# An attention-and-experts kernel: the second expert layer's sum of results taken into the third attention tile by tile, that attention's first queries by tiles, and the context summary moved behind the third expert layer

## The chip, the cores and the metric

One core of a Trainium2 chip runs the whole program in one launch. The metric is device time in microseconds, the median of several runs. A core has TensorE (PE: matmuls and transposes, PEld: its weight loads), VectorE (DVE), ScalarE (ACT), GpSimd (POOL) and SyncE (SP, which here only issues DMAs); each runs its own instructions in order, and they wait for one another on semaphores.

## The reference

A stack of four blocks, each a cross-attention of another kind and a feed-forward part, over x of 32 x 64 tokens with 256 features and a context of the same shape:

```python
x = x + tanh(g_xattn[0]) * _L0_xattn_ref(_layernorm(x), ctx_2048, mask)
x = x + tanh(g_ffn[0])   * _L0_ffn_ref(_layernorm(x), ...)        # 8 experts, 2 per token
x = x + tanh(g_xattn[1]) * _L1_xattn_ref(_layernorm(x), ctx_2048, ...)
x = x + tanh(g_ffn[1])   * _L1_ffn_ref(_layernorm(x), ...)        # 8 ternary experts, 2 per token
x = x + tanh(g_xattn[2]) * _L2_xattn_ref(_layernorm(x), ctx_2048, ctx_2048, ...)  # 32 heads, 8 groups
x = x + tanh(g_ffn[2])   * _L2_ffn_ref(_layernorm(x), ...)        # 7 experts, 3 per token
x = x + tanh(g_xattn[3]) * _L3_xattn_ref(_layernorm(x), ctx_2048, ...)            # context summary
x = x + tanh(g_ffn[3])   * _L3_ffn_ref(_layernorm(x), ...)        # one ternary layer for all
```

The change touches the line ends of the fourth to seventh of these. In `_L1_ffn_ref` a token's output is the sum of its two experts' results, each times its share. In `_L2_xattn_ref` queries come from the normalised x, keys and values from the context; scores by head, softmax, weighted values, an output matrix and a bias. In `_L3_xattn_ref` a decaying scan over the context, averaged over its steps, gives one row per batch entry (the summary, which depends on the context and weights alone); the row is added to the normalised x and normalised again.

## The kernel before

x stays in SBUF as `X`, 16 tiles of 128 tokens (2 batch entries each) by 256 features. Eight makers, one per sublayer, each write the instructions of the five engines; an engine runs its parts of sublayer after sublayer. The count `done` tells that a sublayer has finished a tile.

**Second expert layer** (`layer1_experts`). Tokens are sorted by expert into 39 tiles. Each is gathered by an indirect DMA, goes through up, square and down matmuls, and is scattered to DRAM. SP then reads the results back in five pieces of tiles (0 to 1, 2 to 4, 5 to 7, 8 to 11, 12 to 15; `sync_combine`, L988; the last piece reuses the room of the first and waits until tile 3 is summed), and VectorE adds them to X (`vector_combine`): two multiply-adds a tile (L1000) and the BN stats of the sum (`next_stat`, L223), staggered over the tiles, and only then are all tiles announced in `done`. During the loop of the 39 tiles SP also reads the weights and the context for the summary of the fourth attention (L2083), and the third attention's weights and first four context tiles (`layer2_early`).

**Third attention** (`layer2_attention`). VectorE first aggregates the statistics of all 16 tiles (`vector_means`, L243), GpSimd makes reciprocal deviations from them by fours (L247, L249), and VectorE normalises tiles 0 and 1 into `xn` (L269). TensorE has meanwhile turned the weights and the first context tiles into keys and values; GpSimd spreads the keys by group (`keys`, L2517). Then TensorE and ScalarE compute the context summary (`tensor_summary`, from L2618; `scalar_summary`, to L2608), whose one row per batch entry rests in `router_rows["f0"]` until the fourth attention. Then come the transposes of xn tiles 0 and 1 (`tensor_tokens`, L2705), the queries (`tensor_queries`, L2728), the first scores (L2743), and the loop.

The loop has 64 units of half a batch entry each; eight units (4 batch entries, two tiles) are a part, and an engine's steps are written out by hand for the unit x: VectorE takes the row maximum of a unit's scores (L2662) and subtracts it (L2666), ScalarE exponentiates (L2583) and copies the transposed probabilities (L2586), TensorE transposes them (L2784), multiplies by the values (L2777) and computes the scores three units ahead. Every fourth unit a tile's readout is scaled (L2672, L2674), turned, multiplied by the output matrix (L2806) and added to X (L2680, L223). At the start of a part VectorE normalises the two tiles of the next one (L269); GpSimd adds the bias to two tiles (L2509), spreads the next keys (L2517) and splits one seventh of the third expert layer's weights (L2911, L2915). VectorE's, ScalarE's and TensorE's loops are a written-out first round of 16 units, a hardware loop over the middle, and a written-out end (`over_units`). TensorE issues in order: a step that waits holds all later ones.

**Third expert layer** (`layer2_experts`). 54 tiles through gather, up (L3208), SiLU, down (L3232) and scatter, with VectorE, ScalarE and TensorE in lock step; at its head SP reads the last layer's weights (2 MB) and affine vectors. Afterwards the results are read back and summed by VectorE (L1000), and the fourth attention's first matmul (L3456), which uses the summary, waits for that.

## Time and profile before

| | |
|---|---|
| median of 3 runs | 1189.68 us (1186.41 to 1191.39) |
| the profiled execution: its own time | 1184.58 us |
| its span, first to last instruction | 1182.8 us |
| mean granted TensorE clock | 0.903 of full speed |
| busy: TensorE, VectorE, ScalarE, GpSimd | 77%, 67%, 52%, 37% of the span |

All rows below come from that one execution. A matmul's busy time overlaps its neighbours', idle time of an engine that nobody waits for costs nothing, and shares of the whole span are averages over stages of quite different limits, so the rows are taken from the stages in question.

### The profile page before, as it was taken

The numbers are of one execution on the slowest core, as the hardware profiler recorded it, in microseconds if no ns is written. First come the engines' busy times: TensorE is split into PE (matmuls) and PEld (weight loads), VectorE is DVE, ScalarE is ACT, GpSimd is POOL, SyncE is SP. The second block draws the span as 40 slices with busy tenths as digits, with TensorE's granted clock in tenths as the row PEclk, the third lists the DMA queues.
The fourth block names the chain that finished last, engine by engine and source line by source line (L and its number), as shares of the span: only waits on it lengthen the run. The fifth ranks groups of instructions, "written<-read, shape, count | busy, mean of one in ns | idle before, by whom it ended". The sixth has DMA issues, their size and how long they took to land.

```text
span 1182.8 us, 20508 instructions
## 1 busy us (share of the span) xinstructions
PE 906.9 (77%) x5862; PEld 678.5 (57%) x5877; DVE 788.6 (67%) x2045; ACT 610.7 (52%) x1391; POOL 441.0 (37%) x512
## 2 busy tenths in 40 slices
PE   4669799959997757778778998959798888704386
PEld 3458599957775434435545665537676776503254
DVE  6746558958886776767657756645844453289885
ACT  4754267744442767768235656655244543303564
POOL 3166534520000135664245355320156566606200
PEclk9999999979999888999789999989989998955599
DMA  9745467682000111341810020011042222350001
GB/s 285 142 154 171 143 192 228 204 279 86 15 27 1 37 26 48 97 140 58 262 44 10 19 64 0 1 63 35 9 154 89 82 81 85 97 189 1 1 18 54
DMA packets 95971, 109.19 MB, mean 92 GB/s; under 512 B 14269, under 2 KB 85842, under 8 KB 95874
## 3 DMA queue, kind: packets, MB, share of 16 engines
q1 hardware_dynamic: 84162, 76.76, 21.7%
q0 software_dynamic: 11712, 31.20, 8.2%
q8 instruction: 53, 0.87, 0.3%
q14 instruction: 44, 0.36, 0.1%
HBM read 73.89 MB, written 34.03 MB: 91 GB/s over the span
## 4 chain that ended last, share of the span: by engine, by line
PE 48%; DVE 15%; ACT 10%; issue 8%; another core or an unknown queue 3%; DMA 3%; POOL 2%; SPq 0%; ACTq 0%; DVEq 0%; POOLq 0%
PE bank L3208 6%; PE bank L3232 3%; PE bank L2743 3%; DVE resid L1000 3%; PE bank L1582 2%; PE bank L2324 2%; PE bank L2784 2%; PE bank L2777 2%; PE bank L1608 2%; PE bank L1901 1%; DVE ln_stat L223 1%; PE bank L2728 1%; PE bank L1926 1%; DMA f_back<-f_outputs 1%
## 5 line engine op out<-in xcount | busy, mean ns | idle before, releaser
L2955 POOL DMA_INDIRECT f_got<-f_tokens,f_places x54 | 54.7, 1012 | 71.3 <-DVE f_places L946 55.1
L3114 DVE TENSOR_TENSOR f_act<-f_silu,bank 128x256 f32<-128x256 f32 x54 | 22.8, 421 | 77.0 <-ACT f_silu L3017 52.8
L2961 POOL DMA_INDIRECT f_outputs<-f_y,f_places x54 | 54.6, 1011 | 50.3 <-ACT f_y L3031 36.0
L2517 POOL TENSOR_TENSOR work<-work 128x512 f32<-128x512 f32 x32 | 32.9, 1060 | 93.1 <-ACT work L2545 93.1
L2662 DVE TENSOR_REDUCE work<-bank 128x8 f32<-128x512 f32 x64 | 43.6, 682 | 34.1 <-PE bank L2743 33.9
L1282 POOL DMA_INDIRECT f_outputs<-f_y,f_places x39 | 41.7, 1068 | 56.6 <-ACT f_y L1332 34.2
L2099 POOL DMA_INDIRECT f_got<-f_tokens,f_places x39 | 40.2, 1031 | 55.1 <-DVE f_places L946 37.8
L2107 POOL DMA_INDIRECT f_outputs<-f_y,f_places x39 | 38.5, 987 | 41.8 <-ACT f_y L2162 34.6
L1000 DVE SCALAR_TENSOR_TENSOR resid<-f_back,f_places,resid 128x256 f32<-128x256 f32 x80 | 36.5, 504 | 19.5 <-DMA f_back<-f_outputs 19.5
L3208 PE MATMUL bank<-f_rhi,f_xT_hi 128*128 x108 | 45.1, 417 | 2.4 <-issue 1.4
L2666 DVE TENSOR_TENSOR work<-bank,work 128x512 f32<-128x512 f32 x64 | 44.3, 692 | 3.9 <-ACT work L2583 1.4
L2250 DVE TENSOR_TENSOR f_once<-f_relu,bank 128x512 f32<-128x512 f32 x39 | 26.7, 684 | 29.6 <-remote 13.8
L223 DVE BATCH_NORM_STATS2 ln_stat<-resid 128x6 f32<-128x256 f32 (+1 forms) x112 | 43.4, 416 | 4.1 <-DVE resid L2680 2.9
L3456 PE MATMUL bank<-f_win,work 32*128 32x256 f32 x32 | 12.5, 551 | 43.5 <-DVEq L3130 35.1
L2324 PE MATMUL bank<-tern,f_xq 128*128 x146 | 43.6, 424 | 2.1 <-issue 1.6
L3017 ACT ACTIVATE f_silu<-bank 128x256 f32<-128x256 f32 x54 | 21.0, 389 | 46.7 <-PE bank L3208 34.6
L2583 ACT ACTIVATE work<-work 128x512 f32<-128x512 f32 x64 | 40.3, 630 | 8.0 <-DVE work L2666 7.8
L2586 ACT ACTIVATE work<-bank 128x512 f32<-128x512 f32 x64 | 38.1, 596 | 11.8 <-PE bank L2784 11.5
L3208 PE MATMUL bank<-f_rhi,f_xT_lo 128*128 x108 | 44.1, 409 | 0.0
L3208 PE MATMUL bank<-f_rlo,f_xT_hi 128*128 x108 | 43.5, 403 | 0.0
L2784 PE MATMUL bank<-ident,work 128*128 128x128 f32 x256 | 42.0, 286 | 1.4 <-ACT work L2583 1.4
L2777 PE MATMUL bank<-work 128*32 128x128 f32 x512 | 27.3, 283 | 16.9 <-ACT work L2586 16.7
(547 smaller groups left out, 3176.3 us busy)
## 6 DMA issues: line engine op xcount, KB each, us to landing
f_back<-f_outputs SPq DMA_DIRECT2D x21, 256.0 KB, 4.6
f_back<-f_outputs SPq DMA_DIRECT2D x10, 512.0 KB, 6.8
f_got<-f_sorted SPq DMA_DIRECT2D x39, 129.0 KB
f_sorted<-clear_row SPq DMA_DIRECT2D x1, 4992.0 KB, 24.7
raw<-in_L_ffn_w SPq DMA_DIRECT2D x24, 176.0 KB
tern_raw<-in_L_ffn_gate_w SPq DMA_DIRECT2D x8, 512.0 KB
tern_raw<-in_L_ffn_up_w SPq DMA_DIRECT2D x8, 512.0 KB
tern_raw<-in_L_ffn_down_w SPq DMA_DIRECT2D x8, 512.0 KB
```

The lines of the kernel that those rows point to most:

```text
L223: dve.bn_stats(flat(ln_stat[:, ds(t, 1), :]), x_tile(t)).then_inc(norm_sems[0], 1)
L1000: dve.scalar_tensor_tensor(X[:, t, :], y_back[:, k, t % BACK_SLOTS, :], share[:, k, t:t + 1], X[:, t, :], ALU.mult, ALU.add).then_inc(s.ac ...
L1282: pool.indirect_dma_start(g.outputs, bass.IndirectOffsetOnAxis(ap=dest[:, j:j + 1], axis=0), y_out[:, j % OUT_RING, :], None).then_inc(gon ...
L2324: mm = pe.matmul(bank[b + j % 2][:, :], xq[:, j % 2, c, :], weights[:, ds(at + (m * MAT + c * I), I)], start=c == 0, stop=c == DC - 1)
L2583: act.activation(prob[:, x % 2, :], score[:, x % 2, :], ACT.Exp, scale=HD ** -0.5).then_inc(s.exp, 1)
L2662: dve.tensor_reduce(top[:, x % 2, :], got, AX.X, ALU.max).then_inc(s.top, 1)
L2666: dve.tensor_tensor(score[:, x % 2, :].rearrange("p (g k) -> p g k", g=GROUPS), got, top[:, x % 2, :].unsqueeze(2).to_broadcast([P, GROUPS ...
L2777: mm = pe.matmul(READ[c * 2 * AUG:(c + 1) * 2 * AUG, pair * P:(pair + 1) * P], vblk[:, slot, c, :], probT[:, (x - 1) % 2, c * P:(c + 1) * ...
L2784: tp = pe.transpose(TURN[:, c * P:(c + 1) * P], prob[:, x % 2, c * P:(c + 1) * P], ident[:, :])
L2955: pool.indirect_dma_start(got[:, j % GATHERS, :], None, tokens, bass.IndirectOffsetOnAxis(ap=sorter.token[:, j:j + 1], axis=0)).then_inc(s ...
L2961: pool.indirect_dma_start(outputs, bass.IndirectOffsetOnAxis(ap=sorter.dest[:, j:j + 1], axis=0), y_out[:, j % OUT_RING, :], None).then_in ...
L3208: mm = pe.matmul(bank[2 + j % 2][:, :], x[:, j % 2, c, :], w[:, ds(where[j] + c * UP_COLS, UP_COLS)], start=n == 0, stop=n == 3 * DC - 1)
```

## The change

The sum of the second expert layer's results is no longer done at that layer's end. `done` is raised before it. In the third attention VectorE sums tiles 0, 1 and 2, normalises tiles 0 and 1, sums tile 3, and enters the loop, where it sums one more tile behind every third unit (x = 1, 4, ... 34). A tile's sum now carries its own BN stats and aggregate. GpSimd makes reciprocal deviations by pairs of tiles (`deviations`): the first pair before the keys of part 0, the second behind them, the rest in later parts (`DEVIATIONS_AT`), and the splitting of weights is put off in places (`WEIGHTS_AT`: none in part 4, two in part 7). VectorE's loop is written out for all units. The first queries are made for one tile at a time, in four PSUM banks; the first scores wait for the first tile's queries alone. The context summary, with the reads of its weights and of the 2 MB of context, leaves the second expert layer and the start of the third attention, and goes to the third expert layer: the weights are read at the head of its loop, the context behind its 20th tile, and TensorE and ScalarE compute behind the loop.

```diff
-  sp.dma_start(raw_in, io["L3_xattn_W_in"].rearrange("(a p) k -> p a k", p=P)).then_inc(weight.loaded, 16)   # layer1_experts, sync
...
-  for i in range(BLOCKS):
-      sp.wait_ge(s.up, 14 + 4 * i)
-      sp.dma_start(context_in[i], block_of(io["ctx_2048"], i)).then_inc(layer3_lead.here, 16)
   layer2_early.vector(dve)                              # layer1_experts, vector
-  vector_combine(dve, K, sorter.share, y_back, s)
   dve.sem_inc(done, TILES)
+  def combine_tile(dve, t):
+      for c, (a, b) in enumerate(BACK):
+          if t == a:
+              dve.wait_ge(s.back[c % 4], 16 * K * (c // 4 + 1))
+      for k in range(K):
+          dve.scalar_tensor_tensor(X[:, t, :], y_back[:, k, t % BACK_SLOTS, :], sorter.share[:, k, t:t + 1], X[:, t, :],
+                                   ALU.mult, ALU.add).then_inc(s.acc[k], 1)
+          dve.wait_ge(s.acc[k], t + 1)
+      dve.bn_stats(ln_stat[:, t, :], X[:, t, :]).then_inc(s.stat, 1)
+      dve.wait_ge(s.stat, 2 * t + 1)
+      dve.bn_aggr(ln_mv[:, t, :], ln_stat[:, t, :]).then_inc(s.stat, 1)
...
+  DEVIATIONS_AT = {1: (2,), 2: (3,), 3: (4,), 4: (5,), 5: (6, 7)}      # layer2_attention
+  WEIGHTS_AT = {1: (0,), 2: (1,), 3: (2,), 5: (3,), 6: (4,), 7: (5, 6)}
+  UP_FRONT = 4
...
+  sp.wait_ge(norm.rstd, norm.all_there)                 # sync, at its end
...
-  keys(0)                                               # gpsimd
   pool.wait_ge(*before)
-  pool.sem_clear(early.range)
-  norm.gpsimd_stats(pool)
+  def deviations(h):
+      layer1_tail.combined(pool, 2 * h + 2)
+      if h == PARTS - 1:
+          pool.sem_clear(early.range)
+      norm.gpsimd_pair(pool, h)
+  deviations(0)
+  keys(0)
+  deviations(1)
   pool.wait_ge(s.bias, 1)
   biased(0)
   for h in range(1, PARTS):
       biased(h)
       keys(h)
-      layer2_weights.gpsimd(pool, h - 1)
+      for x in DEVIATIONS_AT.get(h, ()):
+          deviations(x)
+      for x in WEIGHTS_AT.get(h, ()):
+          layer2_weights.gpsimd(pool, x)
...
   dve.wait_ge(*before)                                  # vector
-  norm.vector_means(dve)
-  dve.wait_ge(m.given, 1)
+  dve.sem_inc(norm.stat, 2 * TILES)
+  for t in range(UP_FRONT - 1):
+      layer1_tail.combine_tile(dve, t)
   for t in range(PT):
       vector_norm(dve, t, t)
+  layer1_tail.combine_tile(dve, UP_FRONT - 1)
...
+          if x % 3 == 1 and UP_FRONT + x // 3 < TILES:   # in the step, behind L2666
+              layer1_tail.combine_tile(dve, UP_FRONT + x // 3)
...
-  over_units(dve, step, 10)
+  for x in range(UNITS + 10):
+      step(0, x)
...
-  tensor_summary(pe)                                    # tensor, ahead of the loop
-  for stage in (tensor_tokens, tensor_queries):
-      stage(pe, 0, 0)
-  for x in (0, 2):
-      tensor_scores(pe, 0, x)
+  for e in range(PT):
+      tensor_first_tokens(pe, e)
+  for e in range(PT):
+      tensor_first_queries(pe, e)
+      tensor_scores(pe, 0, 2 * e)
...
+  def load_context(sp):                                 # layer2_experts; CONTEXT_AT = 20
+      sp.wait_ge(s.up, CONTEXT_AT)
+      for i in range(BLOCKS):
+          sp.dma_start(summary_context[:, i * BT:(i + 1) * BT, :], block_of(io["ctx_2048"], i)).then_inc(m.here, 16)
...
   sp.wait_ge(s.up, 2)                                   # sync
+  load_weights(sp)
   layer3_lead.sync(sp)
   layer3_lead.sync_sizes(sp)
+  load_context(sp)
   sync_combine(sp, K, NT, outputs, y_back, s, gone_up_to)
...
+  scalar_summary(act)                                   # behind the loops of scalar and tensor
...
+  tensor_summary(pe)
```

`tensor_summary` and `scalar_summary` do what they did, with other banks, and the weights are turned first.

## Rows read from the trace of the kernel before

**Rows 1.** The page, part 4: shares of the chain that ended last, by engine

```profile
PE 48%; DVE 15%; ACT 10%; issue 8%; another core or an unknown queue 3%; DMA 3%; POOL 2%; SPq 0%; ACTq 0%; DVEq 0%; POOLq 0%
```

**Rows 2.** The chain in order of time, 560 to 660: start us, us, what

```profile
574.41 0.88 DVE resid L1000 x2
...
594.76 1.06 POOL ln_rstd L249
...
598.67 3.79 PE bank L2728 x8
...
604.71 0.70 DVE work L2662
...
605.44 0.69 DVE work L2666
```

**Rows 3.** Timeline, 556 to 612: start, us, engine, line, operation, idle before and releaser

```profile
570.41 1.28 DVE L1000 SCALAR_TENSOR_TENSOR resid<-f_back,f_places,resid 128x256 f32<-128x256 f32 x3 [4.47 <-DMA f_back<-f_outputs]
...
576.90 2.88 PE L2618 MATMUL bank<-ctx_sb,scan_strip 128*32 128x256 f32 x8
...
577.28 0.56 ACT L2549 ACTIVATE work<-bank 64x128 f32<-64x128 f32 x2
...
577.53 4.59 POOL L2517 TENSOR_TENSOR work<-work 128x512 f32<-128x512 f32 x4 [11.25 <-ACT work L2545]
...
577.78 2.26 DVE L1000 SCALAR_TENSOR_TENSOR resid<-f_back,f_places,resid 128x256 f32<-128x256 f32 x2
...
593.62 0.37 ACT L2608 ACTIVATE f_win<-bank 32x256 f32<-32x256 f32 x1 [2.99 <-PE bank L2641]
...
594.41 0.19 POOL L247 TENSOR_SCALAR ln_ve<-ln_mv 128x4 f32<-128x4 f32 x1 [12.29 <-DVE ln_mv L243]
...
596.90 1.08 PE L2705 MATMUL bank<-ident,xn 128*128 128x128 f32 x4 [3.31 <-DVE xn L269]
```

**Rows 4.** Three source lines: duration ns min/median/max, first and last start

```profile
L1000 DVE SCALAR_TENSOR_TENSOR resid<-f_back,f_places,resid x80: 458/474/1262, 570.4 to 1062.2; 128x256 f32<-128x256 f32 x80
...
L223 DVE BATCH_NORM_STATS2 ln_stat<-resid x112: 397/417/431, 5.9 to 1104.1; 128x6 f32<-128x256 f32 x104, - x8
...
L243 DVE BATCH_NORM_AGGREGATE ln_mv<-ln_stat x64: 147/149/183, 383.5 to 1064.4; 128x2 f32<-128x6 f32 x64
```

**Rows 5.** Windows: length; busy PE, PEld, DVE, ACT, POOL (instructions); PEclk, DMA share, GB/s

```profile
598.70:604.70 6.00, 4.91 (x14) 3.27 (x16) 0.00 (x0) 0.60 (x1) 4.01 (x7) 0.66 0.01 3
...
658.02:680.50 22.48, 20.82 (x170) 13.38 (x170) 15.12 (x27) 13.77 (x30) 10.87 (x12) 1.00 0.04 13
```

**Rows 6.** Groups by line, VectorE, 635.5 to 748.12: busy us, mean ns, idle before

```profile
L269 DVE TENSOR_SCALAR xn<-resid,ln_mv,ln_rstd 128x256 f32 (+1 forms) x10 | 8.7, 906 | 0.3 <-issue 0.2
```

**Rows 7.** Timelines of VectorE and of ScalarE, 644 to 669

```profile
648.10 0.69 DVE L2666 TENSOR_TENSOR work<-bank,work 128x512 f32<-128x512 f32 x1
...
655.93 0.69 DVE L2666 TENSOR_TENSOR work<-bank,work 128x512 f32<-128x512 f32 x1
...
661.80 0.69 DVE L2662 TENSOR_REDUCE work<-bank 128x8 f32<-128x512 f32 x1 [3.13 <-PE bank L2743]
...
665.81 0.48 DVE L2680 SCALAR_TENSOR_TENSOR resid<-bank,gates,resid 128x256 f32 x1 [2.59 <-PE bank L2806]
...
648.82 0.63 ACT L2583 ACTIVATE work<-work 128x512 f32<-128x512 f32 x1 [0.81 <-DVE work L2666]
...
660.73 0.63 ACT L2583 ACTIVATE work<-work 128x512 f32<-128x512 f32 x1
```

**Rows 8.** Waits, 604.7 to 790: who waited for whom, us, times, longest

```profile
POOL f_logits L586 <- DVE resid L2680: 27.6, 1, 27.6
```

**Rows 9.** Waits, 860 to 1066

```profile
PE bank L3456 <- DVEq L3130: 35.1, 1, 35.1
```

**Rows 10.** Windows in the third expert layer's loop, columns as in rows 5

```profile
860.00:880.00 20.00, 19.63 (x102) 16.62 (x103) 10.81 (x27) 8.13 (x26) 10.32 (x11) 0.86 0.54 186
...
980.00:1000.00 20.00, 15.15 (x80) 12.56 (x80) 6.70 (x18) 7.02 (x22) 12.42 (x13) 0.83 0.25 80
```

More of the change, by code:

```diff
@@ L262, in vector_tile @@
             def vector_tile(dve, t, k, into):
-                there = sublayer * TILES + (t // 2 * 2 + 2 if sublayer == 2 else (t - k) + BT)
+                there = sublayer * TILES + (t // 2 * 2 + 2 if sublayer in (2, 4) else (t - k) + BT)
                 if isinstance(t, int):
@@ L2415, in layer2_attention @@
             norm = make_norm(4)
-            s, m = Names(), Names()
+            s = Names()
             (
@@ L2694, in tensor_context, with tensor_first_tokens, tensor_first_queries @@
                 tp.then_inc(s.ctx_ps, 1)
+            def tensor_first_tokens(pe, e):
+                hold(pe, norm.xn, norm.first * BT + e + 1)
+                if e == 0:
+                    pe.wait_ge(s.kT, 1)
+                    pe.wait_ge(s.vblk, 2)
+                for c in range(DC):
+                    tp = pe.transpose(FIRST_TOKENS[e][:, c * P:(c + 1) * P], xn[:, e, c * P:(c + 1) * P], ident[:, :])
+                tp.then_inc(s.x_ps, 1)
+            def tensor_first_queries(pe, e):
+                pe.wait_ge(s.xT, e + 1)
+                for m in range(2):
+                    for c in range(DC):
+                        mm = pe.matmul(FIRST_QUERIES[e][:, m * P:(m + 1) * P], wqT[:, c, m, :], xT[:, c, e * P:(e + 1) * P], start=c == 0, stop=c == DC - 1)
+                mm.then_inc(s.q_ps, 1)
             def tensor_tokens(pe, h, at):
                 hold(pe, norm.xn, norm.first * BT + h * PT + PT)
-                if isinstance(h, int) and h == 0:
-                    pe.wait_ge(s.kT, 1)
-                    pe.wait_ge(s.vblk, 2)
-                else:
-                    hold(pe, s.cT, h * DC + DC)
+                hold(pe, s.cT, h * DC + DC)
                 for c in range(DC):
@@ L2925, in down_w @@
                 return w[:, at:at + D]
+            m = Names()
+            m.here, m.given, m.kept = late.all[29:32]
+            was_m = count_weights(loaded=16 * 4, turned=1, ready=2)
+            summary_raw = ctx_sb[:, :, :].rearrange("p k d -> p (k d)")
+            raw_in, raw_out = (summary_raw[:, n * DC * D:(n + 1) * DC * D].rearrange("p (a k) -> p a k", a=DC) for n in range(2))
+            summary_turned = ctx_in[:, :, :].rearrange("p k d -> p (k d)")
+            w_in, w_out = (summary_turned[:, n * DC * D:(n + 1) * DC * D].rearrange("p (a k) -> p a k", a=DC) for n in range(2))
@@ new lines, in layer2_experts @@
+            summary_rows = xn[:, :, :].rearrange("p k d -> p (k d)")
+            bias_in, bias_out, pooled_rows = summary_rows[0:1, 0:D], summary_rows[0:1, D:2 * D], summary_rows[0:BATCH, 2 * D:3 * D]
+            pooled, state = (summary_rows[:, 3 * D + n * DC * BATCH:3 * D + (n + 1) * DC * BATCH].rearrange("p (c b) -> p c b", c=DC) for n in range(2))
+            summary_context = over("f2_summary_context", xhi_at, DC * TOK, [P, TILES, D])
+            POOLED, POOLED_T, TURNED, STATE, RESULT = bank[0], bank[1], bank[2:4], bank[4], bank[5]
```

162 lines of the change are left out of this document (81 added, 81 removed).

## The prediction

> **What bounds the kernel now.** I read the page's chain first: TensorE carries about half of it, VectorE and ScalarE a quarter together [rows 1]. That is an average over eight stages, so the next view is the chain in order of time around the third attention, where the change lies. From 574.41 it runs on VectorE: the weighted sum of the second expert layer's results, tile after tile; then GpSimd's reciprocal deviation (594.76), the normalised tiles, transposes, the queries (598.67, 3.79 us) and the scores; the attention's first row maximum starts at 604.71 [rows 2]. The timeline of the same stretch shows a second chain beside it that ends at the same moment: TensorE and ScalarE compute the context summary from 576.90 to 593.62 + 0.37 = 593.99, while GpSimd waits for VectorE's means until 594.41 [rows 3]. So neither half of the change would by itself start the attention earlier: moving the sum alone leaves the summary in the way, and the reverse. The third view is the busy time of one round of eight units inside the attention: 22.48 us, TensorE busy 20.82 of them at a granted clock of 1.00 (2.4 GHz), VectorE 15.12, GpSimd 10.87 [rows 5]; the other full rounds are like it. The loop is TensorE's; VectorE has 7.4 us a round to spare on average.
>
> **Part 1: the start.** I rebuild it from the same rows. A tile of the sum is now a strict sequence: two multiply-adds of 0.46, BN stats 0.42, aggregate 0.15 [rows 4], with about 0.04 between an instruction and the next that needs it (L2666 starts at 605.44, L2662 before it ends at 605.41 [rows 2]): 2 x 0.46 + 0.42 + 0.15 + 4 x 0.04 = 1.65 us. Tiles 0 and 1 start at 570.41, when their rows have landed [rows 3], and end at 573.7. GpSimd's pair of deviations takes from 594.41 to 594.76 + 1.06 = 595.82 in the trace [rows 2, 3], 1.4: so 575.1. Tile 2's rows land at 574.41 [rows 2]: 576.05; then normalised tiles 0 and 1 at 0.4 each (estimate: a multiply-add of the same size without its second operand): 576.9. TensorE needs these and the copied values, which end at 577.28 + 0.56 = 577.84 [rows 3]; four transposes at 1.08 [rows 3]: 579.0. Half of the queries is half of 3.79: 580.9. From the end of the queries to the first row maximum went 604.71 - 602.46 = 2.25, copy and scores [rows 2]: 583.2.
>
> That isn't what ends last. VectorE's loop begins with normalised tiles 2 and 3, which need the second pair of deviations, and GpSimd runs that behind the keys of the first four batch entries: those begin at 577.53 and take 4.59 [rows 3], so 582.1 + 1.4 = 583.5. Then GpSimd adds the bias to tiles 0 and 1 in the same moments in which VectorE normalises 2 and 3; with GpSimd at work such a tile took 0.9 on average in the loop [rows 6]. First row maximum: 583.5 + 1.7 = 585.2. **Gain at the start: 604.71 - 585.2 = 19.5 us.** Its ends: 20.4 if the two tiles meet nobody, 17.5 if tile 3 and the keys stretch each other, or if TensorE's clock, which stood at 0.66 on average in the six microseconds ahead of the loop [rows 5], comes up later.
>
> **Part 2: what the loop gives back.** Twelve tiles of the sum (4 to 15) go into VectorE's steps at units 1, 4, 7, ... 34. By themselves they are 12 x 1.65 = 19.8 us of VectorE against 35 units x 7.4 / 8 = 32 us of its spare time. But that time isn't spread evenly: in the round shown VectorE waits 3.13 us for scores at 661.80, behind position 5 of the round, and 2.59 at 665.81, behind position 6, and works nearly without a break elsewhere [rows 7]. How much lead a unit has is read from the end of L2666 to the start of ScalarE's exponential. Unit 16, position 0, ends at 648.10 + 0.69 = 648.79, and the exponential, having waited 0.81 for it, starts at 648.82: none. Unit 20, position 4, ends at 656.62 and is used at 660.73: 4.1 us [rows 7]. So a tile behind positions 2 to 6 is hidden by lead or falls into the waits; behind 7 and 0 it is on the path, behind 1 about half.
>
> The twelve stand behind positions 1, 4, 7, 2, 5, 0, 3, 6, 1, 4, 7, 2. Nine of them (all but 7, 0, 7) I cost at nothing; what hides them is TensorE's work on the units ahead, and if that cover were gone each would cost 1.65. The tiles behind units 7 and 16 meet GpSimd: two multiply-adds beside the keys at 577.78 took 2.26 [rows 3], the longest single one 1.26 instead of 0.46 [rows 4], so such a tile costs 3.0 to 3.2, and the two together 6. I take 1 off, since TensorE still has the unit before to finish when an exponential is late. The one behind unit 31 meets less, because in that part the change leaves GpSimd's weights out; what it costs, normalising beside an idle GpSimd gives back. Sum: **5 us given back**; ends 0 and 12 (three at 3.2, and 0.3 for each of the others).
>
> These rows carry a rule of the Trainium skill too (SBUF — State Buffer, section "SBUF: two separate sides"): VectorE with two operands in SBUF and a GpSimd instruction that reads SBUF need the same pair of ports, held exclusively for the whole instruction, and the later one waits. The trace agrees: the multiply-adds, two such operands, went to 1.26 us, while BN stats, one operand, never took over 0.43. The rule speaks against this change, which takes the sum out of a stretch where GpSimd was mostly idle.
>
> **Part 3: what else moves.** VectorE's loop is written out in full, 32 units more of code: nothing, or up to 3 us once if it is late in coming. SP's reads of the third layer's weights still wait for tile 3 of the sum, which ends at 578 to 580: nothing. SP also waits at the attention's end for the last deviations, with only the next router's reads behind it, which are needed after the attention. GpSimd's last two pieces of weights slip behind the last keys, 11 us; it waited 27.6 us for the attention's end [rows 8]. The summary now follows the third expert layer's last matmul, where TensorE waits 35.1 us for the sum on VectorE [rows 9]; it took 17 us (576.90 to 593.99): hidden, and if that cover were gone, 17. Its reads, 2 MB of context and 0.5 MB of weights, leave the second expert layer's loop for the third's, the context behind that loop's 20th tile. Reads of 2 MB stand at the head of that loop already: in 860 to 880 TensorE was busy 19.63 of 20 us beside them [rows 10]. So 1 us, between 0 and 5 (what TensorE lost in the worst stretch of that loop, 980 to 1000 [rows 10]); their absence in the second layer's loop 0, plus or minus 2.
>
> **Sum**, on the profiled execution: 1184.58 - 19.5 + 5 + 1 = 1171.1. That execution lay 0.4% under the median of the runs (1189.68), so on the median's scale 1171.1 x 1.0043 = **1176 us**, 1.1% faster.
>
> **Rivals.** (a) *Nearly all comes off:* the loop swallows all twelve tiles and the second layer's loop gains 2: 1184.6 - 20.4 - 2 = 1162, on the median's scale 1167. For it: 32 us of spare time against 20. Against it: unit 16 has no lead.
> (b) *GpSimd takes it back:* every tile meets GpSimd, 12 x 3.2 = 38 us against 32 of spare time, a third to a half of it on the path: 13 to 19 back, 1179 to 1185 profiled, 1184 to 1190 on the median's scale. For it: the rows at 577.78. Against it: GpSimd is idle half of each round.
> (c) *Slower:* VectorE becomes the bound of the first 35 units, because its waits behind positions 5 and 6 can't be filled. A round is then 15.1 + 2.67 x 3.2 + 5.7 = 29.3 instead of 22.5, over 4.4 rounds 30 us: 1195 profiled, 1200 on the median's scale. It decides from 1.6 us a tile on the path (19.5 / 12): once each tile costs its whole undisturbed time, nothing is gained. A falling clock would add to it: with TensorE busy 15.15 of 20 us the granted clock was 0.83 [rows 10]. Against it: the lead of 4 us at position 4.
> (d) *It doesn't start earlier:* something else holds the first scores, so that moving both chains frees nothing. The keys are there at 577.5, so I see only GpSimd's order, which is in the sum; counted with (b).
>
> **Chances.** Forecast 0.70 (3 to 9 us given back: 1173 to 1181 on the median's scale), (a) 0.10, (b) and (d) 0.15, (c) 0.05. A measurement tells a difference of about 0.5% (6 us) from no change: faster by over that 0.80, within it 0.14, slower 0.06. The range takes in (a) and the better half of (b): 1167 to 1187.
>
> **What would show it.** The first L2662 at 584 to 586 and not at 604.7; no summary ahead of the attention, but one behind the third expert layer's loop while VectorE sums; the pair of normalised tiles ahead of the first unit waiting for GpSimd. The first four rounds 0 to 3 us longer than 22.5, the rounds behind unit 35 unchanged; single multiply-adds of 1.2 us beside GpSimd; late exponentials behind units 7 and 16. If the first rounds take over 26 us each, or the clock in them falls under 1.00, (b) or (c) holds. If the third layer's loop grows by over 4 us behind its 20th tile, the context's reads cost more than my 1.

## The result and the profile after

The kernel after takes 1170.76 us (median of 8 runs, 1165.47 to 1171.87) against 1189.31 for the kernel before (8 runs): ratio 0.9832, 95% interval 0.9812 to 0.9852, a gain of 18.6 us by the medians (1.6%) and of 1.7% by the ratio, which is estimated from all runs. Forecast were 1176 and 13 us. The profiled execution after took 1173.65 us (span 1171.5, granted clock 0.904), only 10.9 less than that of before (1184.58), because neither stands at the median of its kernel: before's lay 4.7 below, after's 2.9 above. So the profiles are compared stage by stage. From the first sum of a tile to the attention's first row maximum the kernel saves 21.6 us (34.30 before, 12.73 after). Against that, the profile after is 3.7 longer ahead of the second expert layer's first gather (431.17 against 427.43; 426.9 to 431.4 over all the profiles), 1.8 shorter in that layer's loop, and 1.6, 2.8 and 4.8 longer in the stretches B, C and D of the table below. Of these only the 1.6 is traced to the change; the 3.7, 2.8 and 4.8 lie in stretches that vary without it. The page's part 4, shares of the chain that ended last, shows GpSimd's share up and VectorE's nearly as it was [rows 1]:

```profile
PE 49%; DVE 16%; issue 11%; ACT 9%; POOL 5%; DMA 2%; another core or an unknown queue 1%; DVEq 0%; SPq 0%; ACTq 0%; POOLq 0%
```

The chain in order of time, after (start us, us, what), answers to [rows 2]:

```profile
572.25 2.08 PE bank L2702 x4
574.32 3.32 PE bank L2706 x16
...
577.66 0.39 ACT work L2563
...
578.13 4.22 POOL work L2515 x4
...
582.44 0.19 POOL ln_ve L258
...
582.72 0.71 POOL ln_rstd L260
...
583.45 1.55 DVE xn L269 x2
585.00 0.61 DVE work L2635
```

No sum of a tile stands in it, and no summary. Instead: TensorE makes the first keys and values (572.25, 574.32), ScalarE copies them (577.66), GpSimd spreads the keys for 4.22 us, then computes the second pair of deviations, VectorE normalises tiles 2 and 3, and the row maximum of the first unit starts. The timeline of the same stretch shows what runs beside it, and answers to [rows 3]:

```profile
572.19 1.01 DVE L2283 SCALAR_TENSOR_TENSOR resid<-f_back,f_places,resid 128x256 f32<-128x256 f32 x2 [4.33 <-DMA f_back<-f_outputs]
...
577.70 1.76 DVE L2283 SCALAR_TENSOR_TENSOR resid<-f_back,f_places,resid 128x256 f32<-128x256 f32 x2
...
578.64 1.08 PE L2678 MATMUL bank<-ident,xn 128*128 128x128 f32 x4 [1.02 <-ACT work L2567]
...
582.57 1.13 PE L2731 MATMUL bank<-work 64*128 64x512 f32 x4 [0.72 <-POOL work L2515]
...
583.39 2.87 POOL L2507 TENSOR_TENSOR resid<-resid,work 128x256 f32<-128x256 f32 x4
583.45 1.55 DVE L269 TENSOR_SCALAR xn<-resid,ln_mv,ln_rstd 128x256 f32<-128x256 f32 x2 [3.32 <-POOL ln_rstd L260]
...
584.92 0.68 DVE L2635 TENSOR_REDUCE work<-bank 128x8 f32<-128x512 f32 x1
```

VectorE's third and fourth tile are done by 580.1 and the scores by 583.70; VectorE then waits 3.32 us for GpSimd (583.45). The windows of the rounds of eight units, after (length; busy PE, PEld, DVE, ACT, POOL; granted clock; DMA share; GB/s), answer to [rows 5]:

```profile
584.92:605.78 20.86, 16.74 (x132) 10.25 (x130) 17.50 (x31) 12.21 (x26) 11.01 (x14) 1.00 0.65 204
605.78:627.76 21.98, 20.86 (x168) 13.38 (x168) 19.00 (x35) 13.22 (x29) 11.98 (x15) 1.00 0.04 13
627.76:652.02 24.26, 20.96 (x168) 13.43 (x168) 21.38 (x39) 13.91 (x30) 12.23 (x15) 1.00 0.04 12
```

and the first three of the kernel before:

```profile
604.71:623.82 19.11, 15.71 (x124) 9.66 (x124) 13.26 (x19) 10.63 (x22) 8.31 (x10) 1.00 0.05 14
623.82:647.28 23.46, 21.76 (x180) 13.87 (x180) 15.59 (x28) 14.32 (x31) 12.13 (x14) 1.00 0.04 13
647.28:669.86 22.58, 20.86 (x168) 13.42 (x168) 15.13 (x28) 13.74 (x30) 10.87 (x13) 1.00 0.05 13
```

VectorE is 3.4 to 6.3 us busier in a round, but the rounds change by only +1.75, -1.48 and +1.68: what the first loses the second gives back, and what stays is the third's. The multiply-adds, by their source line (duration ns min/median/max, first and last start) [rows 4]:

```profile
L2283 DVE SCALAR_TENSOR_TENSOR resid<-f_back,f_places,resid x32: 451/485/1301, 572.2 to 679.9; 128x256 f32<-128x256 f32 x32
```

And the summary, in TensorE's timeline, sits where the fourth attention's first matmul (1052.17) waits anyway [rows 9]:

```profile
1016.60 1.04 PE L2958 MATMUL bank<-ident,ctx_sb 128*128 128x128 f32 x8
1017.57 7.09 PE L2966 MATMUL bank<-f_summary_context,scan_strip 128*32 128x256 f32 x32
...
1052.17 3.75 PE L3521 MATMUL bank<-f_win,work 32*128 32x256 f32 x8 [22.29 <-issue]
```

Its last copy on ScalarE runs from 1029.92 to 1030.30, 13.7 us after its first transpose, and 22 us of that wait are left.

One table for all kernels, from the timelines of their profiled executions, from start to start: A from the first sum of a tile to the first row maximum; B from the first to the last row maximum of the attention; C from there to the attention's last addition to x; D from the third expert layer's first gather to its last scatter. Medians are to be compared within a group only (groups 2, 3 and 4 ran on three different chips); the kernel before took 1189.31, 1187.74, 1189.57 and 1180.06 in the four groups. Ratios are to it, and are estimated from all runs, so they are not the quotients of the medians.

| group | kernel | median us | ratio (95%) | A | B | C | D |
|---|---|---|---|---|---|---|---|
| 1 | before | 1189.31 | | 34.30 | 170.80 | 11.04 | 174.68 |
| 1 | after | 1170.76 | 0.9832 (0.9812 to 0.9852) | 12.73 | 172.41 | 13.84 | 179.50 |
| 2 | summary at the start | 1185.34 | 0.9978 (0.9954 to 1.0002) | 30.72 | 172.44 | 11.83 | 179.26 |
| 2 | sum at the layer's end | 1187.02 | 0.9995 (0.9972 to 1.0017) | 30.89 | 170.37 | 13.81 | 178.49 |
| 2 | no summary | 1168.69 | 0.9842 (0.9804 to 0.9881) | 14.16 | 173.96 | 11.13 | 175.56 |
| 2 | tiles at 7 and 0 | 1181.99 | 0.9955 (0.9936 to 0.9974) | 12.99 | 185.35 | 11.97 | 176.19 |
| 3 | after, again | 1170.26 | 0.9835 (0.9806 to 0.9863) | 14.14 | 172.59 | 13.72 | 175.24 |
| 3 | tiles at 4 and 5 | 1165.67 | 0.9803 (0.9773 to 0.9833) | 13.47 | 171.50 | 12.14 | 172.80 |
| 3 | pair between keys | 1169.20 | 0.9824 (0.9799 to 0.9849) | 11.53 | 172.59 | 12.07 | 174.87 |
| 3 | tiles 4 and 5, pair | 1166.90 | 0.9799 (0.9771 to 0.9827) | 13.57 | 171.11 | 11.13 | 174.68 |
| 4 | context ahead | 1163.74 | 0.9860 (0.9838 to 0.9882) | 12.75 | 172.45 | 12.14 | 173.06 |
| 4 | tiles 4 and 5, context | 1160.37 | 0.9817 (0.9792 to 0.9842) | 13.50 | 170.71 | 14.02 | 175.41 |
| 4 | tiles 4 and 5, pair, context | 1159.51 | 0.9805 (0.9782 to 0.9828) | 12.20 | 171.56 | 12.00 | 175.08 |
| 4 | context read twice | 1164.11 | 0.9850 (0.9829 to 0.9872) | 13.75 | 172.70 | 12.08 | 174.00 |

### The profile page after: what moved, and what is told of

Its sections match the earlier page's. It is cut to its first block, busy times and chain, and to the rows that moved or that the text cites. A ratio compares the mean times of both kernels' runs of the same rounds, so it can differ in the third digit from the quotient of the medians.

```text
span 1171.5 us, 20420 instructions
## 1 busy us (share of the span) xinstructions
PE 913.3 (78%) x5870; PEld 684.0 (58%) x5885; DVE 793.1 (68%) x2045; ACT 612.0 (52%) x1393; POOL 448.8 (38%) x520
## 4 chain that ended last, share of the span: by engine, by line
PE 49%; DVE 16%; issue 11%; ACT 9%; POOL 5%; DMA 2%; another core or an unknown queue 1%; DVEq 0%; SPq 0%; ACTq 0%; POOLq 0%
PE bank L3272 5%; PE bank L3296 3%; PE bank L2326 3%; PE bank L1582 3%; POOL f_sorted L1275 3%; PE bank L2731 2%; PE bank L2772 2%; PE bank L1608 2%; PE bank L2765 2%; PE bank L1901 2%; DVE resid L1000 2%; PE bank L1926 1%; PE bank L3632 1%; PE bank L2706 1%; PE bank L1909 1%
## 5 line engine op out<-in xcount | busy, mean ns | idle before, releaser
L2515 POOL TENSOR_TENSOR work<-work 128x512 f32<-128x512 f32 x32 | 32.9, 1060 | 74.8 <-ACT work L2563 74.8
L2326 PE MATMUL bank<-tern,f_xq 128*128 x146 | 46.1, 444 | 2.2 <-issue 2.1
L2604 ACT ACTIVATE work<-bank 128x512 f32<-128x512 f32 x64 | 38.1, 595 | 11.3 <-PE bank L2772 11.2
L258 POOL TENSOR_SCALAR ln_ve<-ln_mv 128x2 f32<-128x2 f32 x16 | 3.3, 208 | 101.5 <-DVE ln_mv L1482 93.5
L3296 PE MATMUL bank<-f_rhi,f_aT_hi 128*128 x108 | 36.0, 333 | 5.4 <-DVE f_aT_lo L3182 3.0
L223 DVE BATCH_NORM_STATS2 ln_stat<-resid 128x6 f32<-128x256 f32 x96 | 36.9, 416 | 3.3 <-DMA resid<-in_x 0.8
```

Source lines behind the costliest of these rows:

```text
L2326: mm = pe.matmul(bank[b + j % 2][:, :], xq[:, j % 2, c, :], weights[:, ds(at + (m * MAT + c * I), I)], start=c == 0, stop=c == DC - 1)
L3296: mm = pe.matmul(bank[6 + i % 2][:, 0:D], a[:, i % 2, c, :], w[:, ds(where[i] + (DOWN_AT + c * D), D)], start=n == 0, stop=n == 3 * IC - 1)
```

## The experiments

### Each half of the change alone

The prediction says that two chains end together, so that neither half would start the attention earlier. First the sum by tiles without the summary's move:

```diff
@@ layer1_experts, sync: the reads of before are back
+                for i in range(BLOCKS):
+                    sp.wait_ge(s.up, 14 + 4 * i)
+                    sp.dma_start(context_in[i], block_of(io["ctx_2048"], i)).then_inc(layer3_lead.here, 16)
@@ third attention, scalar and tensor, between the first keys and the first tokens
+                scalar_summary(act)
+                tensor_summary(pe)
@@ third expert layer
-                load_weights(sp)
-                load_context(sp)
-                scalar_summary(act)
-                tensor_summary(pe)
```

> The sum stays by tiles in the attention and the first queries by tiles; the summary of the context goes back between the first keys and the first tokens, its reads back into the second expert layer. Theory (two chains end together in the kernel before, so neither half starts the loop earlier by much): the summary's last copy stands at about 594 as before, and tokens, copy, queries and scores by tiles follow it in about 5.5 us, so the first row maximum comes near 599.5 (604.71 before, 584.92 after the whole change); the loop still pays its 4.4 for the tiles, and the third expert layer's loop loses the 3.7 to 4.8 that it had grown by. Time against before -5 + 4.4, ratio 0.999 (0.995 to 1.003). Rival (the sum by tiles alone carries the gain): first row maximum near 587, ratio 0.98.

Its chain in order of time:

```profile
576.33 3.31 PE bank L2778 x16
579.64 9.57 PE bank L2588 x32
...
596.90 0.38 ACT f_win L2578
...
601.49 2.08 PE bank L2803 x4
```

The summary's matmuls and copies fill the chain from 579.64 to 597.28, and the first row maximum comes at 603.61 in its own profile. Its first sum of a tile began 2.48 later than before's (572.89), so this is 601.1 on the scale of the expectation: 1.6 later than the theory's 599.5 and 14 later than the rival's. A falls by 3.6 of 34.3, the loop pays for the tiles, and the time doesn't tell from no change.

The other half, the summary moved and the sum left at the layer's end:

```diff
@@ layer1_experts, vector
                 layer2_early.vector(dve)
+                vector_combine(dve, K, sorter.share, y_back, s)
                 dve.sem_inc(done, TILES)
@@ third attention, vector; GpSimd's deviations and weights as before
-                for t in range(UP_FRONT - 1):
-                    layer1_tail.combine_tile(dve, t)
+                norm.vector_means(dve)
...
-                        if x % 3 == 1 and UP_FRONT + x // 3 < TILES:
-                            layer1_tail.combine_tile(dve, UP_FRONT + x // 3)
```

> The summary stays in the third expert layer and the first queries by tiles; all 16 tiles of the sum, their statistics and the four blocks of deviations go back ahead of the attention's first normalising. Theory (two chains): VectorE's statistics end near 595 as before, deviations and normalising follow in 1.6, tokens to scores in about 5.5: first row maximum near 602 (604.71 before, 584.92 after); the loop gives nothing back (170.8 long, 172.4 after), the third expert layer's loop keeps its growth of 3.7 to 4.8. Time against before -2.7 + 4, ratio 1.001 (0.997 to 1.005). Rival (the summary's removal alone carries the gain): first row maximum near 587, ratio 0.985.

Its timeline ahead of the first maximum:

```profile
596.00 1.17 DVE L243 BATCH_NORM_AGGREGATE ln_mv<-ln_stat 128x2 f32<-128x6 f32 x16
...
597.90 1.38 DVE L269 TENSOR_SCALAR xn<-resid,ln_mv,ln_rstd 128x256 f32<-128x256 f32 x4 [0.73 <-POOL ln_rstd L249]
...
598.61 1.09 PE L2670 MATMUL bank<-ident,xn 128*128 128x128 f32 x4 [19.19 <-DVE xn L269]
...
602.54 1.13 PE L2723 MATMUL bank<-work 64*128 64x512 f32 x4 [0.72 <-ACT work L2549]
...
603.71 0.69 DVE L2629 TENSOR_REDUCE work<-bank 128x8 f32<-128x512 f32 x1 [4.43 <-PE bank L2723]
```

Here VectorE's aggregates come at 596.00 and TensorE waits 19.19 us for the normalised tiles. The first maximum, less the 2.41 by which the first sum began later (572.82), stands at 601.3, near the theory's 602; A falls by 3.4. Alone, the halves save 3.6 and 3.4 us of A; together 21.6, and 20.2 in the second profile of after. Two chains of equal length gave nearly everything only when both were gone. How much of the 3.4 and 3.6 is due to the first queries by tiles, which both kernels kept, wasn't tried.

### What the summary costs in the third expert layer

In the profile after, D was 4.8 longer than before, and the prediction had said that over 4 us behind the 20th tile would mean that the context's reads cost more than its 1. So first everything of the summary was taken out:

```diff
-                load_weights(sp)
-                load_context(sp)
...
-                scalar_summary(act)
+                act.activation(router_rows["f0"][0:BATCH, :].rearrange("b (a k) -> b a k", a=2),
+                               ident[0:BATCH, :].unsqueeze(1).to_broadcast([BATCH, 2, P]), ACT.Copy).then_inc(m.kept, 1)
...
-                tensor_summary(pe)
+                pe.wait_ge(m.kept, 1)
```

> The kernel after without any summary work: no reads of the context and of its weights in the third expert layer, no matmuls and copies for it; its result is replaced by a copy of constants, so what the kernel gives is not the reference's. Theory (the reads and the summary cost the third expert layer what its loop grew by): first gather to last scatter of the third layer back from 179.5 to about 175.5, time 4 less than after, ratio to before 0.980. Rival (that growth is variation between executions, as the 3.6 of the first expert layer, whose code is the same): the stretch stays at 178 to 180, ratio 0.983.

D came out at 175.56, which is the theory's number, but the ratio, 0.9842, lies on the rival's side and its interval takes in the ratio of after. And the kernel with the summary at the start, whose third layer reads no context either, showed D at 179.26. Then the context was read twice:

```diff
-                for i in range(BLOCKS):
+                for i in range(2 * BLOCKS):
+                    if i >= BLOCKS:
+                        sp.wait_ge(m.here, 16 * BLOCKS + 16 * (i - BLOCKS))
...
-                    pe.wait_ge(m.here, 16 * BLOCKS)
+                    pe.wait_ge(m.here, 2 * 16 * BLOCKS)
```

> The kernel after, reading the context a second time in the third expert layer's loop (four more reads of 0.5 MB, one behind the other, into the same place). Theory (the reads take nothing measurable from the loop): first gather to last scatter of the third layer within the 173 to 180 of the kernels so far, ratio 0.983. Rival (each 2 MB costs the 4 us by which the loop was longer in the profile after): 183 or more, ratio 0.987.

The windows of D, with the context read twice and then without any read (columns as above):

```profile
834.61:1008.61 174.00, 151.60 (x885) 126.78 (x886) 76.54 (x194) 75.77 (x223) 109.44 (x108) 0.97 0.39 123
```

```profile
836.21:1011.77 175.56, 152.87 (x876) 126.88 (x876) 76.57 (x194) 75.86 (x223) 109.72 (x107) 0.95 0.30 95
```

The loop with over four megabytes more (DMA share 0.39 against 0.30, 123 GB/s against 95) is the shorter one by 1.6 us, though on another chip; on its own chip the three kernels that read the context once have D at 173.06 to 175.41, on both sides of its 174.00. The ratio, 0.985, lies between the two expectations, but a kernel on the same chip that reads the context once ("context ahead", below) has 0.986. So the reads cost nothing that can be seen, and the 4.8 us of the profile after are variation between executions: its second profile, with the reads in, has D at 175.24. The first profile says so too: SP issues the context's reads at 913.04, 74.8 us after the first gather, and by VectorE's 20th product of a tile (SiLU times up), 71.0 us after that gather, the loop was already 3.6 behind the one before (67.4); behind it only 1.2 more were lost.

### Where a tile costs nothing, and where it costs its price

The prediction costs tiles by their position in a round of eight units. Two kernels move the twelve tiles, and with them one of GpSimd's pairs of deviations and one piece of its weights, and leave the work as it is:

```diff
-            DEVIATIONS_AT = {1: (2,), 2: (3,), 3: (4,), 4: (5,), 5: (6, 7)}
-            WEIGHTS_AT = {1: (0,), 2: (1,), 3: (2,), 5: (3,), 6: (4,), 7: (5, 6)}
+            DEVIATIONS_AT = {1: (2,), 2: (3,), 3: (4,), 4: (5,), 5: (6,), 6: (7,)}
+            WEIGHTS_AT = {1: (0,), 2: (1,), 3: (2,), 6: (3, 4), 7: (5, 6)}
+            TILES_AT = (0, 1, 7, 8, 15, 16, 23, 24, 31, 32, 39, 40)
...
-                        if x % 3 == 1 and UP_FRONT + x // 3 < TILES:
-                            layer1_tail.combine_tile(dve, UP_FRONT + x // 3)
+                        if x in TILES_AT:
+                            layer1_tail.combine_tile(dve, UP_FRONT + TILES_AT.index(x))
```

> The same twelve tiles, put after the units 0, 1, 7, 8, 15, 16, 23, 24, 31, 32, 39, 40: ten of them at positions 7 and 0 of a round of eight, beside the round's two normalisings. Theory (position decides what a tile costs: at 7 and 0 VectorE is on the path and shares its port with GpSimd, 2 to 3 us each in the trace after; elsewhere hidden): the loop from first maximum to last grows from 172.4 to 185 to 192, time 1184 to 1191, ratio near 0.998 (0.994 to 1.003). Rival (each tile costs VectorE its 1.5 us wherever it stands, or nothing): loop 172 to 174, ratio 0.983 to 0.985.

B grows to 185.35, the low end of the theory's 185 to 192 and far from the rival's 174. Eleven of its tiles stand at 7 or 0 (the one after unit 0 too), and B is 14.8 longer than the 170.6 of the two kernels without tiles in the loop (170.80, 170.37). The theory's reason holds only in part: four of the twelve (behind units 7, 8, 15 and 23) have a multiply-add stretched beside GpSimd, to 0.71 to 1.38 us, and the other eight ran at 0.47 to 0.49 each. The second kernel differs from it in one line:

```diff
+            TILES_AT = (4, 5, 12, 13, 20, 21, 28, 29, 36, 37, 44, 45)
```

> The same twelve tiles, two in each round of eight units at positions 4 and 5 (after units 4, 5, 12, 13 and so on to 45), one pair per round, and the weights whose place the read rows still hold only after the last tile. Theory (position decides): no tile meets GpSimd's keys, biases or weights beside the normalising, each costs its uncontended 1.6 us and is hidden by ScalarE and TensorE; first to last maximum 170 to 171 instead of 172.4, time 1 to 2 less than after, ratio 0.982. Rival (every tile costs what it costs after, wherever it stands): 172 to 173, ratio 0.983.

B is 171.50 here, half a microsecond over what the theory gave, and 171.11, 170.71 and 171.56 in the three kernels that combine these positions with another edit: 0.1 to 1.0 above 170.6 for all twelve tiles. The same instructions cost 14.8 us in one place and under 1 in another. GpSimd isn't what makes the difference, and the expectation that no tile at 4 and 5 meets its keys was wrong: with tiles at 4 and 5 those behind units 5, 13, 21, 29 and 37 have a multiply-add stretched to 1.15 to 1.23 us beside the keys, and cost nothing that can be seen. The beginning of the second round in the kernel with 7 and 0, VectorE's timeline, shows one part:

```profile
604.02 1.23 DVE L2283 SCALAR_TENSOR_TENSOR resid<-f_back,f_places,resid 128x256 f32<-128x256 f32 x2
...
605.84 2.55 DVE L269 TENSOR_SCALAR xn<-resid,ln_mv,ln_rstd 128x256 f32<-128x256 f32 x2
608.31 0.68 DVE L2636 TENSOR_REDUCE work<-bank 128x8 f32<-128x512 f32 x1
...
609.63 1.73 DVE L2283 SCALAR_TENSOR_TENSOR resid<-f_back,f_places,resid 128x256 f32<-128x256 f32 x2
...
612.71 0.68 DVE L2636 TENSOR_REDUCE work<-bank 128x8 f32<-128x512 f32 x1
```

Sum, normalising, maximum, subtraction and sum of the next tile follow each other without a break, so every tile delays the next maximum. The other part is what stands behind the tile at position 0 in VectorE's order: the scaling of a readout, which TensorE turns next. TensorE's timeline there, and its waits for that scaling over the whole of B (us, times, longest):

```profile
612.94 0.41 PE L2790 MATMUL bank<-ident,work 128*128 128x128 f32 x2 [2.00 <-DVE work L2650]
```

```profile
PE bank L2790 <- DVE work L2650: 9.0, 5, 2.5
```

This wait comes once in each of the seven profiles with the tiles where after has them (1.5 or 1.6 us), and not at all before, with the sum at the layer's end, or in the four kernels with tiles at 4 and 5, although there too a readout's scaling stands behind the tile at 4. So 9.0 of the 14.8 us are this wait. The rest goes with the clock: TensorE was busy for 161.2 us of B (154.6 before, 157.3 with 4 and 5), at a granted clock of 0.90, 0.94 and 0.93 in the first, second and fourth round; the first round's also stood at 0.90 with tiles at 4 and 5.

Time against after on the same chip: 1165.67 against 1170.26. The medians differ by 4.6 us (1 to 2 expected), and by 3.4 in the pair with the context ahead (1160.37 against 1163.74), though the intervals of the ratios overlap. B explains 1 to 2 of that; where the rest is was not found.

### What ends the start now

The kernel after once more, unchanged:

> The kernel after, unchanged, in another execution, to tell apart what repeats from what varies. Theory (repeats): first sum row to first maximum 12.5 to 13, first to last maximum 172 to 173, ratio 0.983. Theory (varies, with no cause in the change): first gather to last scatter of the third expert layer, 174.7 before, 179.5 after, 179.3 in the kernel whose third layer reads no context, comes out anywhere from 174 to 180; last maximum to last sum of the attention, 11.0 before and 13.8 after, anywhere from 11 to 14. Rival (the context reads cost the third layer 4 us): 179 to 180 again.

B repeats to 0.2 us, and D, 175.24, falls on the theory's side. A did not repeat as expected (14.14, not 12.5 to 13): the rows that return for the sum came earlier against the keys, and the first maximum follows the keys. From the start of the keys on GpSimd it is 6.79 us in the first profile and 6.59 in the second. Then the pair of deviations was taken out from behind the keys:

```diff
-                keys(0)
-                deviations(1)
+                keys(0, range(2))
+                deviations(1)
+                keys(0, range(2, QB))
```

> GpSimd computes the second pair's deviations after two of the four first keys, instead of after all four. Theory (the last thing ahead of the first row maximum is that pair: it waits behind 4.2 us of keys, and VectorE normalises tiles 2 and 3 ahead of its first maximum): the pair is there near 581.5 instead of 583.4 on the scale of after, the maximum waits for the scores instead, first sum row to first maximum 11.2 to 11.6 instead of 12.73, time 1 to 1.5 less, ratio 0.982. Rival (the scores of the first two units end it anyway): 12.4 to 12.8, ratio 0.983.

Its chain in order of time:

```profile
576.66 2.32 POOL work L2515 x2
...
579.34 0.71 POOL ln_rstd L260
...
580.07 2.18 DVE xn L269 x2
...
582.26 0.70 DVE work L2636
```

In this chain the pair is ready at 580.04, 3.4 after the first key instead of 5.3 (583.43 in the chain of after), and the maximum comes 5.6 after it instead of 6.79. A is 11.53, as expected; the normalising now meets the last two keys (2.18 instead of 1.55). In the time, 0.9824, it can't be told from after. Together with the tiles at 4 and 5:

> Tiles at positions 4 and 5 and the pair between the keys, together. Theory: both add, 11.2 to 11.6 and 170 to 171, time 2 to 3.5 less than after, ratio 0.980 to 0.981. Rival (the earlier start is lost again in the first round, where GpSimd's keys come later): ratio as with the tiles alone, 0.982.

A is 13.57, not 11.2 to 11.6, and in the time, 0.9799, it can't be told from the tiles alone. The pair was as early, but now the scores ended last, and they took twice as long. The windows of the scores in this kernel, and in the one with the pair alone:

```profile
580.70:582.80 2.10, 2.08 (x5) 0.60 (x5) 0.88 (x1) 0.00 (x0) 2.10 (x3) 0.50 1.10 348
```

```profile
581.00:582.30 1.30, 1.21 (x5) 0.48 (x6) 1.28 (x3) 0.00 (x0) 1.30 (x3) 1.00 1.09 381
```

The granted clock is 0.50 (1.2 GHz) in the one and 1.00 (2.4 GHz) in the other. So what such an edit saves at this place depends on the clock of the execution as well. Last, TensorE's first context ahead of the weights' copies:

```diff
+                tensor_context(pe, 0, 0, TURN)
                 pe.wait_ge(weight.ready, was.ready + 2 * DC + 4)
-                for stage in (tensor_context, tensor_keys):
-                    stage(pe, 0, 0)
+                tensor_keys(pe, 0, 0)
```

> The kernel after, with TensorE's transposes of the first context moved ahead of its wait for the weights' copies (into another PSUM bank), so that they run while ScalarE copies the weights. Theory (with sum and summary out of the way, the chain that prepares the first keys, TensorE and ScalarE in turn, is what the start waits for, not the rows that return for the sum): ScalarE's copy of the context starts 1.0 sooner, and so do the keys and the second pair of deviations behind them; from the start of the last weight transposes to the first row maximum 16.1 to 16.6 instead of 17.1 to 17.5 (after, twice), ratio 0.982 to 0.983. Rival (the rows of the sum end it): 17.0 to 17.5, ratio 0.983 to 0.984.

From the start of the last weight transposes to the copy of the keys it takes 9.02 us instead of 9.86 and 10.54, and to the first maximum 16.43, inside the theory's 16.1 to 16.6 (17.12 and 17.60 in the two profiles of after). So in this profile the keys' chain is what the start waits for. The ratio, 0.986, is above both expectations and does not show the microsecond: the kernel with the context read twice has 0.985 on the same chip. The combinations:

> Tiles at positions 4 and 5, and the first context ahead. Theory (the two gains are in different places and add): first to last maximum near 171.5 as with the tiles alone, the start 1 less, ratio 0.979 to 0.980. Rival (the earlier start is waited away in the first round): ratio 0.980 to 0.981, as with the tiles alone.

The start did not come 1 sooner: from the weight transposes to the copy of the keys it is 9.02 again, but to the first maximum 17.32. Here the rival of the last experiment came true: VectorE waited for the rows of the sum's third tile,

```profile
574.56 1.01 DVE L2283 SCALAR_TENSOR_TENSOR resid<-f_back,f_places,resid 128x256 f32<-128x256 f32 x2 [1.42 <-DMA f_back<-f_outputs]
```

summed the fourth beside the keys in 2.44 us, and the scores took 2.08 at the lower clock. B is 170.71. So with the keys a microsecond sooner the start waits for the keys in one profile and for the returning rows in the other.

> Tiles at positions 4 and 5, the pair between the keys and the first context ahead. Theory (with the pair out of its way and the keys sooner, the scores behind the first tokens end the start): from the start of the last weight transposes to the first row maximum 14.5 to 16, unless TensorE's clock stands at its lower level in the scores, as in the kernel with the first two; ratio 0.978 to 0.980. Rival (nothing beyond the tiles): 0.980 to 0.981.

As they stand, 0.9817 lies above both expectations, and 0.9805 fits the rival of the second kernel. But the ratios of this group lie some 0.002 above those of the last, so they are read against the 0.986 and 0.985 of its two kernels that have the tiles where after has them: 0.9817 with the tiles moved, 0.9805 with all three edits. With all three, the way from the weight transposes to the first maximum takes 16.04 us; the scores ended last, at the lower clock again (2.08 us for four matmuls). The median of this last kernel, 1159.51, is 0.4% under the 1163.74 and 1164.11 of those two; from the 1160.37 of the kernel with tiles and context it can't be told.

## Why the prediction was right, and where it missed

**The start** went as the prediction tells it in the profile after: two chains that had to go together (shown by both halves), then GpSimd's order as what ends last, the pair behind four keys, then normalising beside the bias. The term was 19.5 with ends 17.5 and 20.4; measured from the first sum it is 21.6 and 20.2, and from the start of the keys 27.18 (604.71 - 577.53) less 6.79 or 6.59, so 20.4 and 20.6. Mis-sized were the pieces behind the keys' start, 7.67 in the prediction: keys 4.22 and 4.03 instead of 4.59, the pair 1.1 instead of 1.4, normalising 1.55 instead of 1.7.

**The loop** is the step that failed: 5 us given back, measured 1.6 to 2.3 (172.41 to 172.70 in six profiles with the tiles where after has them, against 170.80 and 170.37 without tiles; 173.96 in the kernel without summary, whose first round ran at a granted clock of 0.92). Of the two places, units 7 and 16, only the second cost anything: the first round's 1.75 comes back in the second but for 0.27, and the third round's 1.68 stays. The price was wrong too. It took 3.0 to 3.2 from two multiply-adds beside the keys (2.26, [rows 3]); the ones in question ran beside GpSimd's casting of weights and its bias addition and took 1.22 and 1.73, as VectorE's timeline after shows:

```profile
601.51 1.22 DVE L2283 SCALAR_TENSOR_TENSOR resid<-f_back,f_places,resid 128x256 f32<-128x256 f32 x2
...
629.08 1.73 DVE L2283 SCALAR_TENSOR_TENSOR resid<-f_back,f_places,resid 128x256 f32<-128x256 f32 x2
```

And the path was another. The prediction read the missing lead from ScalarE's exponential, which waits 0.73 for unit 16's subtraction at 629.20; but it waited 0.81 there before, too ([rows 7], 648.82), and the tile comes behind that subtraction. What the tile delays is the scaling of a readout, VectorE's next work of that step. TensorE turns the result in its own order and had not waited for it before; after, it stands still for 1.55 us, about what the whole loop grew by (1.61). First before, then after:

```profile
650.39 0.44 PE L2801 MATMUL bank<-ident,work 128*128 128x128 f32 x2
```

```profile
632.39 0.41 PE L2789 MATMUL bank<-ident,work 128*128 128x128 f32 x2 [1.55 <-DVE work L2649]
```

The port rule that the prediction took from the Trainium skill (SBUF — State Buffer, section "SBUF: two separate sides") shows here too: multiply-adds stretch to 1301 ns beside GpSimd (the source line above), BN stats stay at 0.43. That tiles meet GpSimd was right, then; the price was taken from the longest such meeting in the trace, and a stretched multiply-add costs only where somebody waits behind it.

**The third layer's 1 us** was 0: read twice or not at all, D stays within its variation. **The second layer's loop** without the reads, costed at 0 plus or minus 2, ran from 132.8 to 137.4 in the twelve kernels without them, 134.8 in the mean, and at 136.86 and 136.56 in the two with them: a gain of 2 may be there, no more is shown. The summary is hidden behind the wait, as costed, and took 13.7 instead of 17. GpSimd's late weights cost nothing: it still waits 25.1 us for the attention's end (27.6 before [rows 8]). The prediction's 3 us for VectorE's longer code had no row behind it, and in the attention after no idle time of VectorE over 0.3 us is without something that ends it.

**The sum.** With the measured terms, -20.4 + 1.9 + 0 = -18.5, next to the 18.6 and 19.3 (1189.57 - 1170.26) of the medians. The forecast of 13 was short by 1 at the start, 3 in the loop, 1 in the third layer, all the same way, and the result lies between its own case (1173 to 1181) and rival (a), "nearly all comes off" (1167). That the profiled executions came nearer (1171.1 forecast, 1173.65 measured) is chance: the stretches that vary were longer in the profile after. Rivals (a) and (c) were added up without the third layer's 1, which changes no reading. The kernel with the tiles at 7 and 0, whose loop gave back 14.8, has rival (b)'s number but not its reason: most of its tiles met nobody. Rival (c), VectorE as the bound of every round, didn't come, though the falling clock that it named shows in the kernel with 7 and 0; (d) holds in its weak form alone, GpSimd's order, which was in the sum.

In the profile after the attention's end (C) was 2.8 us longer than before, which no step of the prediction has. It isn't the change's: with the same attention, C is 13.84 and 13.72 in the two profiles of after, 12.08 with the context read twice and 11.13 without summary, and the last section tells what it goes with.

## What to carry to other kernels

Where two chains end at the same moment, cost a change on both together: here each half gave 3.5 us and the whole 20. Work that is spread into a loop costs by its place, not by its length: the same twelve tiles took under 1 us where the next engine had a lead of 4 us, and 14.8 where it had none. Read the lead of each step before choosing, and of everything that the inserted work will stand ahead of, not of the step before it alone: here that was a readout's scaling, and one of its waits was the loop's whole loss. And repeat a profile before a stage of a few microseconds is put down to a change: D moved by 6.7 us among kernels that leave that loop's own work alone, while B repeated to 0.3 in six profiles and was 1.3 off in a seventh, at a lower clock.

## What the runs showed of the hardware

The end of the attention, C, has three lengths, by the granted clock of the stretch, although TensorE's work ahead of it is the same (7.7 us busy of the 10 us around the last maximum, granted clock 1.00, in all the profiles). The windows of C before, after, and with tiles at 4 and 5:

```profile
775.50:786.50 11.00, 6.59 (x55) 4.08 (x53) 3.76 (x9) 3.63 (x8) 0.00 (x0) 1.00 0.00 0
```

```profile
757.30:771.20 13.90, 9.28 (x56) 5.50 (x53) 3.81 (x10) 3.63 (x8) 0.00 (x0) 0.70 0.00 1
```

```profile
753.10:765.30 12.20, 7.57 (x55) 4.60 (x53) 3.80 (x10) 3.62 (x8) 0.00 (x0) 0.91 0.00 1
```

The clock is 1.00, 0.70 and 0.91, the length 11.0, 13.9 and 12.2. TensorE is less busy in this tail than in the loop (6.59 of 11.0 us before, 20.82 of 22.48 in a round [rows 5]), and in some executions it falls to the lower level before the tail ends: the first four matmuls of the output matrix took 2.08 us after, and 1.13 before. What sets the moment isn't visible in these rows. The first scores vary in the same way: they took 1.13 us in both profiles of after and 2.08 in the kernel with the context read twice, whose code is the same up to there. So a microsecond won there by an edit is seen only in some executions.
